# Decoder layer: when two accumulators are zeroed in device memory

## The chip, the cores and the metric

The kernel runs on one core of one Trainium2 chip. The metric is the device time of one execution in microseconds (us). The core has five engines with an instruction stream each: TensorE (PE), VectorE (DVE), ScalarE (ACT), GpSimd (POOL) and SyncE (SP). SP computes nothing here: it waits on semaphores and issues transfers (DMAs).

## The reference, cut to what matters

One decoder layer on x of shape (4, 512, 256), with a layer norm behind each of three blocks:

```python
x = _layernorm(x + attn(x))            # gated linear attention, 16 heads of 16
x = _layernorm(x + xattn(x, ctx, idx)) # each query sees up to 3 keys: idx-2 .. idx
x = _layernorm(x + ffn(x))             # shared MLP + 64 experts, top 8 of 64 per token
```

In the last block each token's row is sent to 8 experts, each expert multiplies its rows in blocks of 128, and the weighted results are added up per token: `out = routed + shared`.

## The kernel before, in words

The first half of the kernel (up to some 500 us) goes over the four batches of 512 tokens; the second half (from there to some 940 us) goes over blocks of expert rows, and a short end normalises and stores.

**The batch half is a software pipeline written out by hand.** Each engine runs `body(c, a, b)` in the order of `batches` (L323): `body(0, None, None)`, `body(1, 0, None)`, then a loop of two turns `body(b + 2, b + 1, b)` for b = 0 and 1, then `body(None, 3, 2)` and `body(None, None, 3)`. In one turn, batch c has its inputs projected (`project_in`, PE L570 and L574 into PSUM, ACT L1005 and L1006 read them), batch a finishes the first attention and builds its table of keys, and batch b goes through the second attention, the router and the shared MLP. The batch inputs have one buffer each: xT (x transposed), ctxT, seg, xb.

The second attention of batch b in one turn: PE makes the queries (L658); DVE reduces 128 products for each of four tiles of 128 tokens with the key rows gathered before (L1314, some 30 us in a turn); DVE forms the logits (L1329 to L1335, tile lg); ACT takes the exponential (L1056, tile ex); DVE normalises it (L1340 to L1342, tiles den and at); POOL and DVE weigh the latents (L1786, L1349, L1357, tiles p and cl); PE transposes and multiplies (L679, L688). Later in the turn PE makes the router logits (L705), DVE chooses the experts, and POOL sends the rows of that batch to the experts (`dispatch`, L1795, 32 indirect DMAs from a software queue).

ACT's order in a turn (L1109) has `inputs(project_in, 0)`, that is the two evictions L1005 and L1006 of batch c's first tile, in front of `second(softmax)`, the exponential L1056 of batch b.

**What SP does in the batch half.** After the constant loads it runs, in program order: `next_x(1)`, `keys(0)`, `next_rest(1)`; then the padding rows of the experts (L435, `expert_rows<-pad`, 64 experts by 128 rows of 1284 bytes, 10.3 MB); then, at L437 to L439, the zeros of the second and third accumulator (`acc<-zero`, two DMAs of 2048 rows of 1 KB each, 2 MB apiece); then the loop. In turn b of the loop it does

- `next_x(b + 2)`: waits until PE has done every `project_in` of the batch before (semaphore pe_in), then loads xT (L360);
- `keys(b + 1)`: waits for POOL's rotated keys (po_rope) and for the key differences of the batch before (po_D), then writes three shifted copies of them into the key table (L402) and one row more (L406);
- `next_rest(b + 2)`: loads ctxT, seg and xb;
- `sums(b)`: four waits on dv_acc, each with one store of 128 KB into the first accumulator (L429).

Behind the loop come `keys(3)`, the load of the first 16 experts' weights (L450, L451), `sums(2)`, and the block table of the second half. POOL's `gather` (L1751) waits until the key table has landed (st_tab). All of SP's DMAs go through one hardware queue (q1); POOL's indirect ones go through a software queue (q0).

**Who needs the zeros.** The second and third accumulator (acc is one tensor in device memory of three parts) are first touched by POOL's scatter-adds (L1845) in the second half. SP waits at L463 for st_pad to count the padding rows and both zero DMAs, ahead of its first load of expert rows (L475).

Of the kernel before, what the change touches and what calls it, by code (L numbers as in the profile page):

```python
# [36 lines left out]
P = 128  # L37
B, S, C = 4, 512, 256
NT = S // P
# [18 lines left out]
NACC = 3  # L58
# [12 lines left out]
def decoder_layer(nc, a_in):  # L71
    ctx = ExitStack()
    with ctx:
        part = [ctx]

        def sb(name, shape, dt=F32):
            return part[-1].enter_context(nc.sbuf_tensor(name, shape, dt))

        def sem(name):
            return ctx.enter_context(nc.semaphore(name))  # L80

        def dram(name, shape, dt=F32):
# [6 lines left out]
        acc = [acc_all[i * RA:(i + 1) * RA, :] for i in range(NACC)]  # L89
# [38 lines left out]
        zero = sb("zero", [P, 512])  # L128
# [145 lines left out]
        ld_w0, ld_bg, ld_wc, ld_w1, ld_w2, ld_in, st_fill, st_pad, st_blk, ld_tab, w_ld, ld_x, gath, disp, disp2 = (  # L274
            sem(s) for s in ("ld_w0", "ld_bg", "ld_wc", "ld_w1", "ld_w2", "ld_in", "st_fill", "st_pad", "st_blk", "ld_tab", "w_ld", "ld_x", "gath", "disp", "disp2"))
# [15 lines left out]
        def n(b, per, c):  # L291

            return b * per + (c + CREDIT)
# [23 lines left out]
        def queries_of(c, a):  # L317

            _, early, _ = parts(None, a if c is not None else None, None)
            _, ahead, _ = parts(None, a if c is None else None, None)  # L320
            return early, ahead
# [28 lines left out]
        def _(sp):  # L350
            def hold():

                sp.sem_inc(sm["held"], 1)
# [41 lines left out]
            def keys(a):  # L395

                sp.wait_ge(sm["po_rope"], n(a, 1, 1))
                hold()
                sp.wait_ge(sm["po_D"], n(a, 1, 0))
                hold()  # L400
                for j in range(WIN):
                    sp.dma_start(table[j:j + LK, j * KD:(j + 1) * KD].rearrange("(t p) k -> p t k", p=P),  # L402
                                 kcs[:]).then_inc(sm["st_tab"], 16)
                sp.wait_ge(sm["ac_mean"], n(a, 1, 1))
                hold()
                sp.dma_start(table[LK + 2:LK + 3, :].rearrange("o (j k) -> (o j) k", j=WIN)[:, 0:LAT],  # L406
                             mrow[:]).then_inc(sm["st_tab"], 16)

            def next_x(c):
                sp.wait_ge(sm["pe_in"], n(c, 2 * NT, 0))  # L410
                hold()
                load_x(c)

            def next_rest(c):

                sp.wait_ge(sm["pe_kcat"], n(c, 1, 0))
                hold()
                sp.wait_ge(sm["po_mask"], n(c, 1, 0))
                hold()
                sp.wait_ge(sm["dv_x1p"], n(c, NT, 0))  # L420
                hold()
                load_rest(c)

            def sums(b):

                for t in range(NT):
                    sp.wait_ge(sm["dv_acc"], n(b, NT, t + 1))
                    hold()
                    sp.dma_start(acc[0][bass.ds(b * S + t * P, P), :], ac0[:, t, :]).then_inc(sm["st_acc"], 16)  # L429
# [4 lines left out]

            sp.dma_start(rows.rearrange("(e r) c -> r e c", e=E)[0:P],  # L435
                         pad[:].unsqueeze(1).broadcast_to([P, E, XW])).then_inc(st_pad, 16)
            for i in range(1, NACC):  # L437
                sp.dma_start(acc[i][0:B * S, :].rearrange("(t p) c -> p t c", p=P),
                             zero[:, 0:C].unsqueeze(1).broadcast_to([P, B * NT, C])).then_inc(st_pad, 16)  # L439
            with sp.Fori(0, B - 2) as b:  # L440
                next_x(b + 2)
                keys(b + 1)
                next_rest(b + 2)
                sums(b)
            keys(B - 1)

            sp.sem_inc(w_ld, 32 * (RING - 1))
# [1229 lines left out]
        def _(po):  # L1677
# [133 lines left out]
            def body(c, a, b):  # L1811
                _, first, second = parts(c, a, b)
                po.sem_clear(sm["po_own"])
                count[0] = 0
                if c is None and a is None:
                    return alone(b)
                for t in range(NT):
                    second(weigh, t)
                first(keys)
                first(residual)  # L1820
                first(windows)
                if b is None:
                    first(gather)
                first(norm1)
                second(norm2, FIRST)
                if b is not None:
                    first(gather)
                second(norm2, REST)
                first(differences)
                second(dispatch, ALL if c is not None else FIRST)  # L1830
# [108 lines left out]
```

## Time and profile before

| what | us |
|---|---|
| median of 3 runs | 975.21 |
| the 3 runs | 973.79, 975.21, 981.12 |
| the profiled execution's own time | 978.03 |
| its span in the trace | 976.2 |

Device time is that of one execution; the span is what the trace covers of it, from the first to the last instruction. All times "at" are us from the span's start. Busy time by engine in the span: PE 819.1 us (84%), POOL 535.8, DVE 519.8, ACT 296.3. An average over the span mixes the two halves, so the prediction reads the batch half turn by turn. Mean granted TensorE clock: 0.919 of full speed.

### The profile page before, as it was taken

How to read it: one execution, taken by the hardware profiler on the slowest of the kernel's cores; microseconds unless marked ns; L12 is line 12 of the kernel's file. 1: busy time of each engine (PE TensorE's matmuls, PEld its weight loads, DVE VectorE, ACT ScalarE, POOL GpSimd, SP SyncE). 2: the span in 40 equal slices, each digit the busy share in tenths (PEclk: the TensorE clock that was granted, in tenths of full speed). 3: DMA queues.
4: the chain of work that ended last, by engine and by line, in shares of the span. 5: the costliest groups of instructions: out<-in, count | busy, mean ns of one | idle time of the engine just before them, and what ended most of it. 6: DMA issues, size and time to landing. Idle time of an engine off the chain costs nothing.

```text
span 976.2 us, 16912 instructions
## 1 busy us (share of the span) xinstructions
PE 819.1 (84%) x3643; PEld 573.9 (59%) x3644; DVE 519.8 (53%) x2625; ACT 296.3 (30%) x763; POOL 535.8 (55%) x512
## 2 busy tenths in 40 slices
PE   5869789897989498577659999999999998999940
PEld 2544456555755475355437777777677775777730
DVE  2255775797579848965713343343334342434326
ACT  2332132213321211011124444444344442444413
POOL 1430086377737763853735666666466654565644
PEclk9979898998999699877779999999899998999985
DMA  8659712240313126720346789988789897688767
GB/s 240 159 158 270 243 33 76 75 159 34 101 45 140 54 66 248 244 95 27 131 128 110 139 187 214 222 195 201 178 181 209 179 196 174 131 181 172 119 155 251
DMA packets 109648, 149.38 MB, mean 153 GB/s; under 512 B 14304, under 2 KB 89033, under 8 KB 109417
## 3 DMA queue, kind: packets, MB, share of 16 engines
q1 hardware_dynamic: 78025, 102.36, 36.3%
q0 software_dynamic: 31008, 46.09, 24.4%
q10 hardware_dynamic: 576, 0.52, 0.2%
q8 instruction: 11, 0.18, 0.1%
q14 instruction: 28, 0.23, 0.1%
HBM read 83.94 MB, written 64.99 MB: 153 GB/s over the span
## 4 chain that ended last, share of the span: by engine, by line
PE 50%; DVE 17%; issue 14%; POOL 8%; DMA 5%; SPq 4%; ACT 1%; ACTq 0%; DVEq 0%; POOLq 0%
PE bank L900 16%; PE bank L920 13%; POOL expert_rows L1795 5%; PE bank L688 4%; DVE p L1314 3%; DMA xg<-expert_rows 3%; PE bank L893 3%; PE bank L913 3%; PE bank L570 3%; PE bank L679 2%; DVE cl L1357 1%; PE bank L629 1%; DVE g L1390 1%; DMA fc<-acc 1%; PE bank L705 1%
## 5 line engine op out<-in xcount | busy, mean ns | idle before, releaser
L1845 POOL DMA_INDIRECT acc<-ye,tw x164 | 255.8, 1560 | 184.6 <-ACT ye L1176 119.5
L900 PE MATMUL bank<-wgu,xgT 128*128 x672 | 216.4, 466 | 0.0
L1795 POOL DMA_INDIRECT expert_rows<-stg,slot x128 | 125.7, 982 | 96.6 <-DVE slot L1434 57.9
L920 PE MATMUL bank<-wd,hT 88*128 x656 | 158.5, 385 | 0.0
L900 PEld LDWEIGHTS bank<-wgu,xgT 128*128 128x128 f32 x672 | 123.3, 194 | 55.1 <-issue 3.0
L920 PEld LDWEIGHTS bank<-wd,hT 88*128 88x128 f32 x656 | 120.0, 193 | 13.7
L1625 DVE TENSOR_TENSOR hh<-sg,bank 128x176 f32<-128x176 f32 x166 | 56.0, 337 | 131.0 <-ACT sg L1169 131.0
L1630 DVE COPY hT<-bank 88x256 f32<-88x256 f32 x166 | 62.6, 415 | 106.1 <-PE bank L913 106.0
L1314 DVE CUSTOM_DVE_ANT_0 p<-bank,dj 128x128 f32<-128x128 f32 x496 | 106.4, 285 | 10.4 <-PE bank L658 10.3
L1169 ACT ACTIVATE sg<-bank 128x176 f32<-128x176 f32 x166 | 52.6, 317 | 170.5 <-PE bank L900 170.5
L1176 ACT ACTIVATE ye<-bank,tw 128x256 f32<-128x256 f32 x164 | 77.4, 473 | 72.2 <-PE bank L920 37.2
L570 PE MATMUL bank<-wcat,xT 128*128 128x512 f32 x128 | 63.9, 635 | 12.4 <-ACT wkc L975 6.4
L1786 POOL TENSOR_TENSOR p<-at,dj 128x1024 f32<-128x1024 f32 x16 | 36.1, 2269 | 65.7 <-DVE at L1342 58.2
L893 PE MATMUL bank<-ident,xg 128*128 128x128 f32 x336 | 53.4, 278 | 18.2 <-DMA xg<-expert_rows 18.0
L893 PEld LDWEIGHTS bank<-ident,xg 128*128 128x128 f32 x336 | 41.7, 142 | 43.7 <-DMA xg<-expert_rows 23.2
L688 PE MATMUL bank<-wo,cT 128*128 128x256 f32 x256 | 60.6, 391 | 2.7 <-issue 1.4
L1164 ACT ACTIVATE xgT<-bank 128x256 f32<-128x256 f32 x168 | 56.1, 381 | 17.2 <-PE bank L893 17.1
L658 PE MATMUL bank<-mabs,qcT 96*128 96x512 f32 x112 | 54.9, 616 | 5.1 <-DVE ac L1446 2.8
L688 PEld LDWEIGHTS bank<-wo,cT 128*128 128x128 f32 x256 | 49.1, 197 | 11.0 <-issue 3.0
L679 PE MATMUL bank<-ident,cl 128*128 128x128 f32 x128 | 22.9, 338 | 35.8 <-DVE cl L1357 34.3
L913 PE MATMUL bank<-ident,hh 128*88 128x128 f32 x332 | 51.1, 275 | 0.1
L570 PEld LDWEIGHTS bank<-wcat,xT 128*128 128x128 f32 x128 | 24.5, 206 | 41.9 <-issue 39.4
(247 smaller groups left out, 1076.1 us busy)
## 6 DMA issues: line engine op xcount, KB each, us to landing
xg<-expert_rows SPq DMA_DIRECT2D x170, 160.5 KB, 2.4
wgu<-in_wgu SPq DMA_DIRECT2D x48, 352.0 KB
expert_rows<-pad SPq DMA_DIRECT2D x1, 10272.0 KB, 44.5
wd<-in_wd SPq DMA_DIRECT2D x48, 176.0 KB
wgu<-in_wgu SPq DMA_DIRECT2D x1, 5632.0 KB
acc<-zero SPq DMA_DIRECT2D x2, 2048.0 KB, 34.6
key_table<-kcs SPq DMA_DIRECT2D x12, 256.0 KB
wd<-in_wd SPq DMA_DIRECT2D x1, 2816.0 KB
```

Of the source, the lines that this page charges most:

```text
L570: last = mm(bk[:, :], xT[:, k, t * P:(t + 1) * P], wcat[:, k, w0:w0 + 2 * C], start=(k == 0), stop=(bk is ab and k == KC - 1))
L688: mm(use[3][:, 0:C], cT[t % 2][:, i, :], wo2[:, i, :], start=(i == 0), stop=False)
L893: last = tr(bank[2 + u % 2][:, k * P:(k + 1) * P], xg[u][:, k * P:(k + 1) * P], ident[:])
L900: last = mm(bank[u % 2][:, 0:2 * I_R], xgT[u][:, k, :], wgu[:, place[u], k, :].rearrange("p o i -> p (o i)"), start=(k == 0), stop=(k == K ...
L913: last = tr(bank[4 + u % 2][0:IH, i * P:(i + 1) * P], hh[u % 2][:, i * IH:(i + 1) * IH], ident[:])
L920: last = mm(bank[6 + u % 2][:, 0:C], hT[u % 2][:, i, :], wd[:, place[u], i, :].rearrange("p o c -> p (o c)"), start=(i == 0), stop=(i == 1))
L1164: f(xgT[u][:], bank[2 + u % 2][:, 0:C].rearrange("p (k t) -> p k t", k=KC), ACT.Copy).then_inc(me["ac_xT"][u], 1)
L1176: f(ye[u][:], bank[6 + u % 2][:, 0:C], ACT.Copy, scale=tw[u][:, 1:2]).then_inc(me["ac_y"][u], 1)
L1314: last = v.tensor_tensor_reduce(out=out[:, g % 2, 2 * h + j, :], in0=(use or (X0, X1, X2, X3)[g])[:, h * KD:(h + 1) * KD], in1=dj[:, t, j, :],
L1630: v.tensor_copy(hT[u % 2][:], bank[4 + u % 2][0:IH, 0:2 * P].rearrange("p (i t) -> p i t", i=2)).then_inc(me["dv_hT"][u], 1)
L1795: g.indirect_dma_start(rows, bass.IndirectOffsetOnAxis(ap=slot[:, t, i:i + 1], axis=0), stg[:, t, :], None).then_inc(disp if t < NT // 2 e ...
L1845: g.indirect_dma_start(acc_all, bass.IndirectOffsetOnAxis(ap=tw[u][:, 0:1].bitcast(I32), axis=0), ye[u][:], None, compute_op=ALU.add).then ...
```

## The change

The loop that issues the two zero DMAs moves down in SP's program: from between the padding rows and the loop over the batches to between that loop and `keys(B - 1)`. The statement itself, its sizes, its semaphore and the wait for it stay.

```diff
             sp.dma_start(rows.rearrange("(e r) c -> r e c", e=E)[0:P],
                          pad[:].unsqueeze(1).broadcast_to([P, E, XW])).then_inc(st_pad, 16)
-            for i in range(1, NACC):
-                sp.dma_start(acc[i][0:B * S, :].rearrange("(t p) c -> p t c", p=P),
-                             zero[:, 0:C].unsqueeze(1).broadcast_to([P, B * NT, C])).then_inc(st_pad, 16)
             with sp.Fori(0, B - 2) as b:
                 next_x(b + 2)
                 keys(b + 1)
                 next_rest(b + 2)
                 sums(b)
+            for i in range(1, NACC):
+                sp.dma_start(acc[i][0:B * S, :].rearrange("(t p) c -> p t c", p=P),
+                             zero[:, 0:C].unsqueeze(1).broadcast_to([P, B * NT, C])).then_inc(st_pad, 16)
             keys(B - 1)
```

## Rows read from the trace of the kernel before

**Rows 1.** The page's chain that ended last: share of the span by engine.
```profile
PE 50%; DVE 17%; issue 14%; POOL 8%; DMA 5%; SPq 4%; ACT 1%; ACTq 0%; DVEq 0%; POOLq 0%
```
**Rows 2.** POOL's timeline, first weighing of each turn: start, us, instruction, [idle before <-releaser].
```profile
122.73 4.80 POOL L1786 TENSOR_TENSOR p<-at,dj 128x1024 f32<-128x1024 f32 x2 [54.34 <-DVE at L1342]
...
225.84 4.79 POOL L1786 TENSOR_TENSOR p<-at,dj 128x1024 f32<-128x1024 f32 x2 [2.21 <-DVE at L1342]
...
327.65 4.79 POOL L1786 TENSOR_TENSOR p<-at,dj 128x1024 f32<-128x1024 f32 x2 [1.69 <-DVE at L1342]
```
**Rows 3.** DVE's timeline, first turn of the loop, around the exponential.
```profile
115.38 0.36 DVE L1335 TENSOR_TENSOR lg<-lg,mx 128x192 f32<-128x192 f32 x1
...
121.30 0.37 DVE L1340 TENSOR_REDUCE den<-ex 128x64 f32<-128x192 f32 x1 [5.10 <-ACT ex L1056]
```
**Rows 4.** ACT's timeline, first turn: the eviction in front of the exponential.
```profile
120.36 0.38 ACT L1005 ACTIVATE gate<-bank 128x256 f32<-128x256 f32 x1 [8.66 <-PE bank L574]
```
**Rows 5.** PE's timeline, first turn and the stretch ahead of it.
```profile
89.19 1.88 PE L570 MATMUL bank<-wcat,xT 128*128 128x512 f32 x4
...
109.49 1.85 PE L612 MATMUL bank<-nd,qT 128*128 128x8 f32 x16
116.35 3.75 PE L570 MATMUL bank<-wcat,xT 128*128 128x512 f32 x4 [5.01 <-DMA xT<-in_xT]
```
**Rows 6.** SP's timeline: start, us until the sequencer is past the issue, DMA, count.
```profile
59.70 0.51 SPq L435 DMA_DIRECT2D expert_rows<-pad  x1
60.25 43.79 SPq L438 DMA_DIRECT2D acc<-zero  x2
104.51 4.76 SPq L360 DMA_DIRECT2D xT<-in_xT  x1
...
285.69 11.77 SPq L429 DMA_DIRECT2D acc<-ac  x4
344.28 1.53 SPq L402 DMA_DIRECT2D key_table<-kcs  x3
```
**Rows 7.** The lines L435, L438 (two rows) and L360 by themselves.
```profile
DMA to landing us min/median/max: 44.5/44.5/44.5
...
L438 SPq DMA_DIRECT2D acc<-zero x2: 9298/21875/34452, 60.2 to 94.7; - x2
...
DMA to landing us min/median/max: 20.1/34.6/49.2
...
DMA to landing us min/median/max: 3.3/3.9/11.6
```
**Rows 8.** Stretch: its us, busy of PE, PEld, DVE, ACT, POOL, clock, DMA share, GB/s.
```profile
104.00:106.00 2.00, 2.00 (x6) 0.76 (x5) 2.00 (x21) 0.00 (x0) 0.00 (x0) 1.00 1.10 389
```
**Rows 9.** Timelines of PE, ACT and DVE, second turn, around the exponential.
```profile
219.38 1.96 PE L570 MATMUL bank<-wcat,xT 128*128 128x512 f32 x4
...
221.77 0.38 ACT L1006 ACTIVATE vs<-bank 128x256 f32<-128x256 f32 x1
...
223.56 0.36 DVE L1335 TENSOR_TENSOR lg<-lg,mx 128x192 f32<-128x192 f32 x1
...
224.40 0.37 DVE L1340 TENSOR_REDUCE den<-ex 128x64 f32<-128x192 f32 x1
```
**Rows 10.** The chain in order of time: router logits of the first and second turn.
```profile
162.49 3.32 PE bank L705 x16
...
265.90 1.75 PE bank L705 x16
```
**Rows 11.** PE's timeline: first transposes of the latents, first and second turn.
```profile
128.66 1.09 PE L679 MATMUL bank<-ident,cl 128*128 128x128 f32 x8 [2.69 <-DVE cl L1357]
...
231.77 1.97 PE L679 MATMUL bank<-ident,cl 128*128 128x128 f32 x8 [5.05 <-DVE cl L1357]
```
**Rows 12.** POOL's timeline: the last batch's first gather of keys.
```profile
357.06 1.13 POOL L1751 DMA_INDIRECT kg<-key_table,idx  x1
```
**Rows 13.** Stretch of 10 us beside the load of the expert weights, columns as in rows 8.
```profile
390.00:400.00 10.00, 9.27 (x34) 5.48 (x33) 9.97 (x85) 1.55 (x5) 7.67 (x8) 1.00 0.85 248
```

## Prediction

> **What bounds the kernel now.** I read the chain that ended last first: by engine, half of it is PE and only 5% DMA [rows 1], so moving 4 MB of zeros can matter only where a transfer sits on the path for a moment. The chain in order of time is of little help in the first turn of the loop, since there it follows POOL back into one long idle time. POOL's own timeline says what that was: 54.34 us until DVE's `at` [rows 2]. So I followed `at` back, engine by engine.
>
> DVE finished the logits `lg` at 115.38 + 0.36 = 115.74, and then sat idle for 5.10 us until ACT's exponential [rows 3]. The exponential needs nothing but `lg`. But ACT works in order, and the two evictions of batch 2's first tile stand in front of it; the first of these came only at 120.36, after 8.66 us of waiting for PE's projection [rows 4]. PE in turn was through with its work for the batch before at 109.49 + 1.85 = 111.34 and waited 5.01 us for xT, the transposed input of batch 2 [rows 5]. So a load was late, and the lateness went PE, ACT, DVE, POOL.
>
> Why was it late? SP's timeline: it issued the padding rows at 59.70 and then was held for 43.79 us in the issue of the two zero DMAs; only at 104.51 did it come to xT, which took it another 4.76 us to issue [rows 6]. xT landed 11.6 us after its issue began (the largest of four, the others some 3.3 to 3.9 [rows 7]), at 116.1, just ahead of PE's start at 116.35. The padding had landed by 104.2 (59.70 + 44.5), and yet the transfers moved 389 GB/s from 104 to 106 [rows 6 to 8]: that was zeros. They stood in front of xT twice, in SP's program and in the queue. In the second turn no bulk transfer stands there, and DVE goes from the start of `lg` to the start of `den` in 224.40 - 223.56 = 0.84 us [rows 9].
>
> **The change part by part.** *Removed from behind the padding rows: two DMAs, 43.79 us of SP's time, and 4.19 MB in the queue.* SP then goes from the padding rows straight to `next_x(2)`. Its wait there is for PE's last projection of batch 1, which ends at 89.19 + 1.88 = 91.07 [rows 5]; so xT is issued at 91.1 instead of 104.5. The padding rows are still in front of it: they land at 59.70 + 44.5 = 104.2 [rows 6, 7]. When does xT land? From below, 91.1 + 3.3 = 94.4, as if the queue were empty. From above, behind all the padding and then with the longest landing that an xT had, 104.2 + 11.6 = 115.8. That 11.6 was measured with the zeros in front, so I take what is nearest, a plain load behind the padding: 104.2 + 3.9 = 108.1. The issue itself may be held, as the zeros' was until 94.7 [rows 7]; that is still long before 104.
>
> How early must it be? In the second turn it takes 221.77 + 0.38 - 219.38 = 2.77 us from PE's first projection matmul to the end of ACT's second eviction [rows 9]. ACT is free in time if that ends by 115.74, so xT may come as late as 112.97. At 108.1 it has 4.9 us to spare, and PE, free at 111.34, waits for it no longer. The next to be late is then `lg` itself, on DVE, as in the second turn.
>
> *First term.* From `lg` to `den` took 121.30 - 115.38 = 5.92 us in the first turn [rows 3] and 0.84 in the second [rows 9]: 5.08 us go.
>
> *Second term, the clock behind it.* From the first weighing on POOL to that of the next turn it was 225.84 - 122.73 = 103.11 us, and then 327.65 - 225.84 = 101.81 [rows 2]: the first turn is 1.30 longer also behind the stall. I see one reason for it: 16 matmuls of the router logits took 3.32 us in the first turn and 1.75 in the second [rows 10], the one at half clock (1.2 GHz), the other at 2.4. After the stall PE's clock had fallen: four matmuls took 3.75 us at 116.35 where the like take 1.88 [rows 5]. With PE's idle time gone, the first turn gets the shape of the second. But the shape of the second has a cost of its own: its first transposes of the latents follow 5.05 us of idle time and take 1.97 us, in the first turn 2.69 and 1.09 [rows 11]. So this term lies between a loss of 0.88 (those transposes slow, the logits slow still) and a gain of 1.30 (all as in the second turn). Being nearer to the second turn, I take half of the gain, 0.65.
>
> *Added behind the loop: the same two DMAs, ahead of `keys(3)`.* The last four stores of `sums(1)` end at 285.69 + 11.77 = 297.46 [rows 6], or 291.7 with everything 5.7 us earlier. Price of the issue: from below, as the padding rows' 0.51; from above, both again 43.79, though 34.45 of that was the first one's wait behind the padding [rows 6, 7]. The nearest is the second one's 9.30, since only zeros are in front of it. SP is free by about 302, and at the worst by 335.5; `keys(3)` is not ready before 344.28 - 5.7 = 338.6 [rows 6]. Price of the transfer: 4.19 MB at 389 GB/s is 10.8 us [rows 8]; at the worst the first one's 49.2 and the second one's 20.1 behind an issue 34.5 later, so 55 us in all [rows 7], which ends at 346.5. The key table, issued at 338.6, would then land a few us behind that, and POOL's gather of it starts at 357.06 - 5.7 = 351.4 [rows 12]. So at every bound the cover holds, if barely at the last: cost 0. If it did not hold, each us over 351.4 would delay POOL's gather by as much. The wait for st_pad comes only ahead of the expert half, and nothing is late there.
>
> The Trainium skill speaks against such a move: "DMA: Bandwidth & Descriptors", section "Rules for kernel authors", says to issue a DMA early, compute, and wait for it late. By that rule alone the old place is the better one, and the sum would be 0 or a loss. The rows show what the early issue costs here, a load queued behind it [rows 5, 6]; and in the new place the wait is still far off.
>
> *Sum.* 5.08 + 0.65 = 5.7 us less: the profiled execution's 978.03 becomes 972.3. Its own time is 2.8 above the median of 975.21, and around its span of 976.2 lie 1.8 us that don't change. The forecast for the median is 975.21 - 5.7 = 969.5. Its own range is 5.08 - 0.88 = 4.2 to 6.4 less, so 968.8 to 971.0, and the runs' own spread (973.79 to 981.12) on top.
>
> **Rivals.** *A: the padding rows alone hold xT.* They are 10.3 of the 14.5 MB, and xT's issue comes while they run. For it: the upper bound of 115.8. Against: the queue still moved zeros at 389 GB/s after 104 [rows 8], so the padding was out of the way by then. If xT came at 116 as before, nothing would be won: 975.2. It decides from a landing later than 112.97 on; each us beyond is a us of the gain lost.
>
> *B, the other side: the zeros crowd out the dispatch of batch 1.* POOL issues that batch's 32 scatter DMAs in the stretch in which SP stores `sums(1)` and behind it, so the zeros now run beside most of them. If the software queue stood still while the zeros pass, POOL would be up to 10.8 us late; it has 1.69 us to spare ahead of its next weighing [rows 2], so 9.1 us would come onto the path. Net of 5.7, that is 3.4 slower: 978.6. It decides from a hold-up of 1.69 + 5.7 = 7.4 us on. Against it: beside the load of the expert weights, with a DMA share of 0.85 and 248 GB/s, POOL still issued 8 dispatch DMAs in 10 us, at 7.67 / 8 = 0.96 us each [rows 13], which is their length elsewhere too. For it: those are loads, the zeros are writes like the dispatch itself, and no row shows both at once.
>
> The Trainium skill, "DMA: Bandwidth & Descriptors", section "Issuing engines are not separate DMA queues", says that DMAs from different issuers run on the same 16 engines and interleave. By it the dispatch's transfers would be stretched, and B could come in part. POOL's pace beside the weights says that its issue does not wait for them [rows 13].
>
> *C: the change doesn't do what it says.* SP could come to xT no sooner if its wait for PE were the later one. It isn't: 91.07 against 104.51.
>
> **How the numbers follow.** Forecast 0.80, A 0.11, B 0.06, all else (a further fall of the clock, a stall moved in the expert half) 0.03. About 1% of the time, 9.75 us, is what a measurement of this kernel can tell from no change. The forecast, A and B all lie within it, so the same gets 0.90. Faster by more would need the gain and 4 us of lucky clock or run spread: 0.06. Slower by more would need B at three times its net price: 0.04. The range goes from 965.0 (the forecast's low end less some 4 us of run spread) to 977.0, which takes in A with 1.8 us of spread and leaves out B.
>
> **What would show it.** In the profile after: SP past the padding at 60.2 and xT issued near 91; no wait of PE for xT in the first turn; `lg` to `den` in under 1 us near 115; POOL's first weighing near 117.6 instead of 122.73; the turn behind it nearer to 101.8 than to 103.1; the zeros issued near 292, with SP idle again ahead of `keys(3)`; POOL's dispatch DMAs of batch 1 still at 0.96 us each; the last gather near 351.4. The prediction is wrong if PE still waits for xT (A), if POOL's weighing of the third turn waits for its own dispatch (B), or if the 5 us are won in the first turn and lost again ahead of the expert half.

## The result and the profile after

The changed kernel ran in 970.46 us (median of 6 runs, 963.58 to 972.57) against 977.57 for the kernel before (6 runs): a ratio of 0.9931, 95% interval 0.9904 to 0.9958. Two more measurements of the changed kernel, in later runs beside the kernel before, gave 0.9946 (0.9925 to 0.9967) and 0.9944 (0.9922 to 0.9967). By these ratios 5.3 to 6.7 of some 975 us were won. The forecast was 5.7 us and 969.5. That 970.46 lies so near to 969.5 is in part luck: the forecast was reckoned from the 975.21 of the first three runs, and against the 977.57 of all six the two medians differ by 7.1.

The profiled execution after took 963.58 us, 14.5 less than the one before, far more than the medians differ. Where that comes from is read in two parts: up to SP's first load of expert rows, and from there on.

SP's timeline after (start, us until the sequencer is past the issue, DMA, count; to be set against [rows 6]), and below it the landing times of the four xT loads:

```profile
61.27 0.51 SPq L435 DMA_DIRECT2D expert_rows<-pad  x1
93.21 2.04 SPq L360 DMA_DIRECT2D xT<-in_xT  x1
...
281.18 11.77 SPq L429 DMA_DIRECT2D acc<-ac  x4
293.16 2.95 SPq L443 DMA_DIRECT2D acc<-zero  x2
339.77 1.54 SPq L402 DMA_DIRECT2D key_table<-kcs  x3
...
498.13 21.15 SPq L475 DMA_DIRECT2D xg<-expert_rows  x12
...
928.53 0.39 SPq L503 DMA_DIRECT2D fa<-acc  x1
```
```profile
DMA to landing us min/median/max: 3.3/3.7/12.8
```

xT is issued 31.9 us behind the padding instead of 44.8, and lands 12.8 later, at 106.0. The first turn of the loop on PE, ACT and DVE after (against [rows 3 to 5]):

```profile
111.39 1.85 PE L612 MATMUL bank<-nd,qT 128*128 128x8 f32 x16
113.10 1.96 PE L570 MATMUL bank<-wcat,xT 128*128 128x512 f32 x4
```
```profile
115.21 0.38 ACT L1005 ACTIVATE gate<-bank 128x256 f32<-128x256 f32 x1 [1.62 <-PE bank L574]
```
```profile
117.28 0.36 DVE L1335 TENSOR_TENSOR lg<-lg,mx 128x192 f32<-128x192 f32 x1
...
118.13 0.37 DVE L1340 TENSOR_REDUCE den<-ex 128x64 f32<-128x192 f32 x1
```

PE goes from one batch to the other without a wait; four matmuls take 1.96 us and not 3.75 (granted clock 1.00 from 113 to 115, 0.50 from 116.4 to 120 before); ACT's evictions are done at 115.87, ahead of `lg` at 117.64; `lg` to `den` is 0.85 us where it was 5.92. (All of the first turn stands 1.9 us later than before, `lg` at 117.28 and not 115.38. Over all the profiles of this study it lies between 114.5 and 117.3, in no order of the edits: the start has this spread.)

POOL after, the first weighing of each turn and the last gather [rows 2, 12], and one dispatch DMA beside the zeros:

```profile
119.56 4.80 POOL L1786 TENSOR_TENSOR p<-at,dj 128x1024 f32<-128x1024 f32 x2 [49.60 <-DVE at L1342]
...
221.47 4.79 POOL L1786 TENSOR_TENSOR p<-at,dj 128x1024 f32<-128x1024 f32 x2 [2.21 <-DVE at L1342]
...
301.42 0.96 POOL L1795 DMA_INDIRECT expert_rows<-stg,slot  x1 [0.30 <-issue]
...
323.15 4.79 POOL L1786 TENSOR_TENSOR p<-at,dj 128x1024 f32<-128x1024 f32 x2 [1.69 <-DVE at L1342]
...
352.51 1.12 POOL L1751 DMA_INDIRECT kg<-key_table,idx  x1
```

The turns take 101.91 and 101.68 us (before: 103.11 and 101.81). The first one is 1.20 shorter, and the chain in order of time shows where: at the router logits, which took 3.32 us at a granted clock of 0.50 and now take 1.85 [rows 10].

```profile
159.25 1.85 PE bank L705 x16
```

From POOL's first weighing to these logits it is 39.69 us (before: 39.76), from their end to the next first weighing 60.37 (before: 60.03). So no other part of the turn became shorter.

**Where the rest of the 14.5 us went.** From `lg` of the first turn to the first load of expert rows it was 502.77 - 115.38 = 387.39 us and is 498.13 - 117.28 = 380.85: 6.54 us won, all that the change can touch. From that load to the first load of the accumulators it was 440.09 (SP's L503 stood at 942.86) and is 928.53 - 498.13 = 430.40: another 9.7 us that the change has no hand in, as the experiments below show. Both together, less the 1.9 of the start, make 14.3 of the span's 14.5.

### The profile page after: what moved, and what is told of

Same layout as the page of the kernel before. It is cut to its first block, busy times and chain, and to the rows that moved or that the text cites. A ratio compares the mean times of both kernels' runs of the same rounds, so it can differ in the third digit from the quotient of the medians.

```text
span 961.7 us, 16912 instructions
## 1 busy us (share of the span) xinstructions
PE 810.9 (84%) x3643; PEld 569.4 (59%) x3644; DVE 520.1 (54%) x2625; ACT 296.3 (31%) x763; POOL 537.0 (56%) x512
## 4 chain that ended last, share of the span: by engine, by line
PE 55%; DVE 16%; issue 13%; POOL 7%; DMA 4%; SPq 2%; ACT 1%; ACTq 0%; DVEq 0%; POOLq 0%
PE bank L900 18%; PE bank L920 13%; PE bank L688 6%; POOL expert_rows L1795 5%; PE bank L893 4%; DVE p L1314 4%; PE bank L913 3%; PE bank L570 3%; PE bank L679 2%; DMA xg<-expert_rows 2%; PE bank L629 1%; DMA acc<-ye,tw 1%; DVE cl L1357 1%; DVE g L1390 1%; PE bank L690 1%
## 5 line engine op out<-in xcount | busy, mean ns | idle before, releaser
L920 PE MATMUL bank<-wd,hT 88*128 x656 | 155.2, 379 | 0.0
L920 PEld LDWEIGHTS bank<-wd,hT 88*128 88x128 f32 x656 | 118.0, 190 | 12.9
L1314 DVE CUSTOM_DVE_ANT_0 p<-bank,dj 128x128 f32<-128x128 f32 x496 | 106.5, 288 | 10.5 <-PE bank L658 10.3
L716 PE MATMUL bank<-sgu,x2T 128*128 128x352 f32 x128 | 48.6, 530 | 0.0
## 6 DMA issues: line engine op xcount, KB each, us to landing
expert_rows<-pad SPq DMA_DIRECT2D x1, 10272.0 KB, 43.6
```

Source lines behind the costliest of these rows:

```text
L920: last = mm(bank[6 + u % 2][:, 0:C], hT[u % 2][:, i, :], wd[:, place[u], i, :].rearrange("p o c -> p (o c)"), start=(i == 0), stop=(i == 1))
L1314: last = v.tensor_tensor_reduce(out=out[:, g % 2, 2 * h + j, :], in0=(use or (X0, X1, X2, X3)[g])[:, h * KD:(h + 1) * KD], in1=dj[:, t, j, :],
```

## The experiments

The times are ratios to the kernel before on the same chip. "Stretch" is the time from `lg` of the first turn to the first load of expert rows, "expert half" that from there to the first load of the accumulators, both of one profiled execution.

| run | ratio (95%) | lg to den, us | stretch, us | expert half, us |
|---|---|---|---|---|
| before | 1 | 5.92 | 387.39 | 440.09 |
| changed | 0.9931 (0.9904 to 0.9958) | 0.85 | 380.85 | 430.40 |
| zeros behind xT | 0.9942 (0.9920 to 0.9964) | 0.85 | 379.31 | 439.67 |
| late xT | 0.9985 (0.9961 to 1.0008) | 6.08 | 387.66 | 437.68 |
| exponential first | 0.9966 (0.9938 to 0.9994) | 0.85 | 383.58 | 436.41 |
| zeros four times | 1.0015 (0.9981 to 1.0048) | 0.85 | 386.36 | 436.62 |
| zeros from POOL | 0.9969 (0.9943 to 0.9995) | 3.73 | 387.46 | 435.67 |
| changed, exponential first | 0.9907 (0.9877 to 0.9938) | 0.85 | 381.03 | 436.86 |
| changed, padding behind xT | 0.9923 (0.9895 to 0.9951) | 0.85 | 379.79 | 437.30 |
| changed, again | 0.9946 (0.9925 to 0.9967) | 0.85 | 380.76 | 440.42 |
| changed, both of these edits | 0.9904 (0.9886 to 0.9921) | 0.85 | 381.00 | 436.72 |
| changed, exponential first, again | 0.9943 (0.9916 to 0.9969) | 0.84 | 380.69 | 436.73 |
| changed, a third time | 0.9944 (0.9922 to 0.9967) | 0.85 | 380.98 | 439.62 |

**Zeros in the old stretch, but behind xT.** Is it the bytes, or their place in front of xT? The edit is shown against the kernel before; SP's loop is written out for it.

```diff
+next_x(0 + 2)
 for i in range(1, NACC):
     sp.dma_start(acc[i][0:B * S, :]...)
-with sp.Fori(0, B - 2) as b:
-    next_x(b + 2)
-    ...
+keys(0 + 1); next_rest(0 + 2); sums(0)
+next_x(1 + 2); keys(1 + 1); next_rest(1 + 2); sums(1)
```

> The loop of SP over the batches is written out, and the two zero DMAs stand in the first turn, right behind the load of xT for batch 2. So they are issued at about 95 us, in the old stretch, but no longer in front of xT. My theory (the zeros cost time only because xT was queued behind them): xT lands at about 106 us as with the change, lg to den takes 0.84 us in the first turn, the batch half ends as with the change, and the time is 5 to 7 us below the kernel before. Rival 1 (the 4 MB themselves disturb the first turn, or their late place helps the expert half): most of the gain is gone, the time is within 2 us of the kernel before, and lg to den may still be short.

Measured: 0.9942, 5.7 us of 975.38, and the whole gain is there. SP's timeline and DVE's:

```profile
90.29 2.65 SPq L360 DMA_DIRECT2D xT<-in_xT  x1
92.99 11.03 SPq L439 DMA_DIRECT2D acc<-zero  x2
```
```profile
114.50 0.36 DVE L1338 TENSOR_TENSOR lg<-lg,mx 128x192 f32<-128x192 f32 x1
115.35 0.37 DVE L1343 TENSOR_REDUCE den<-ex 128x64 f32<-128x192 f32 x1
```

The zeros run at 93 us, in the same part of the program as before the change, and cost nothing once xT is in front of them. The late place is not what helps.

**The changed kernel with xT held back.** The reverse: a late xT without zeros.

```diff
+sp.wait_ge(sm["dv_ttr"], n(0, 16, 15))
 with sp.Fori(0, B - 2) as b:
```

> The changed kernel, with one wait more: SP loads xT for batch 2 only when DVE is through with 15 of its 16 groups of products of batch 0 (some 114 us), so xT lands at about 118 us with no zeros in front of it. My theory: PE waits some 5 us for xT again, lg to den takes 6 to 8 us, and the gain is gone: within 2 us of the kernel before, on either side. Rival 1 (the zeros' traffic and not the late xT): 5 to 7 us faster than the kernel before, as with the change.

Measured: 0.9985, not told apart from the kernel before. PE and DVE:

```profile
117.73 3.75 PE L571 MATMUL bank<-wcat,xT 128*128 128x512 f32 x4 [5.16 <-DMA xT<-in_xT]
```
```profile
122.67 0.37 DVE L1341 TENSOR_REDUCE den<-ex 128x64 f32<-128x192 f32 x1 [5.25 <-ACT ex L1057]
```

PE's wait is back (5.16 us), its half clock behind it too (3.75 us for four matmuls, granted clock 0.50), and DVE's wait for ACT (5.25 us). These three come from the late load alone. So does a longer turn behind them: the router logits take 3.30 us in the chain again, and the first turn 103.29 us (first weighings at 124.10 and 227.39). Over all 13 profiles of the study the first turn takes 102.49 to 104.18 us in the four in which PE waits for xT, and 101.81 to 102.26 in the nine in which it does not.

**The kernel before, with ACT's exponential first.** Does the late load reach the path through ACT's order?

```diff
-inputs(project_in, 0)
 second(softmax)
+inputs(project_in, 0)
```

> The kernel before, its zeros in the old place and xT as late as ever (116 us), but ACT takes the exponential of the second attention in front of the two evictions of the next batch's first tile. My theory (the late xT costs time only through ACT's order): PE still waits some 5 us for xT, but lg to den takes 0.84 us in the first turn, and the time is 3 to 6 us below the kernel before; in the other turns the evictions come some 3 us later at no cost. Rival 2 (the late xT reaches the path through PE or DVE too, whatever ACT's order): less than 1 us is won, and DVE or PE waits for the late projections right behind.

Measured: 0.9966, that is 3.3 us, within the expected 3 to 6. PE still waits, DVE's `den` no longer does, and a part of the wait turns up behind, at DVE's use of the projections:

```profile
114.56 3.75 PE L570 MATMUL bank<-wcat,xT 128*128 128x512 f32 x4 [3.84 <-DMA xT<-in_xT]
```
```profile
115.61 0.37 DVE L1340 TENSOR_REDUCE den<-ex 128x64 f32<-128x192 f32 x1
...
121.24 0.69 DVE L1260 SCALAR_TENSOR_TENSOR qk<-gate,bank 128x512 f32<-128x512 f32 x1 [3.02 <-PE bank L570]
```

The stretch is 383.58 us: 3.8 of the 6.5 us are won without touching a DMA. So ACT's order carried most of the late load to the path, and the rest came another way.

**Four times the zeros in the new place.** How deep is the cover, and does the dispatch suffer?

```diff
 for i in range(1, NACC):
     sp.dma_start(acc[i][0:B * S, :]...)
+for i in range(6):
+    sp.dma_start(spare[i * B * S:(i + 1) * B * S, :]...)
 keys(B - 1)
```

> The changed kernel with six more DMAs of zeros like the two, into a spare tensor, right behind them: 16.8 MB instead of 4.2 in the new place. My theory (in the new place the cover is large: SP idles until about 340 us, the queue is free until the last key table, and POOL's issue of the dispatch doesn't wait for the transfers): POOL's dispatch DMAs of batch 1 stay at 0.96 us each and its weighing in the third turn still waits for DVE; the transfers last until some 350 us, so the last key table lands behind them and the last gather starts 1 to 6 us later; the time is 1 to 6 us above the changed kernel's. Rival B of the prediction (the zeros crowd out the dispatch): its DMAs take longer than 0.96 us each, the weighing of the third turn waits for POOL, and the time is 10 us or more above the changed kernel's.

Measured: 1.0015, 7 to 8 us above the changed kernel's three ratios, more than the 1 to 6 expected; by the stretch, 386.36 - 380.85 = 5.5. POOL's timeline, then a stretch of 5 us near the end of the transfers (last number: GB/s):

```profile
301.41 0.96 POOL L1799 DMA_INDIRECT expert_rows<-stg,slot  x1 [0.30 <-issue]
...
320.63 4.79 POOL L1790 TENSOR_TENSOR p<-at,dj 128x1024 f32<-128x1024 f32 x2 [1.69 <-DVE at L1346]
...
357.67 1.11 POOL L1755 DMA_INDIRECT kg<-key_table,idx  x1 [7.91 <-DMA key_table<-mrow]
```
```profile
350.00:355.00 5.00, 5.00 (x28) 4.15 (x29) 1.69 (x7) 1.64 (x4) 0.00 (x0) 1.00 0.96 301
```

Rival B falls: beside some 340 GB/s POOL issues its dispatch at the old pace and still waits 1.69 us for DVE in the third turn. What breaks is the other bound of the prediction, the key table behind the zeros. The last gather waits 7.91 us for it and starts, reckoned from `lg`, 7.4 us later than in the changed kernel (242.64 against 235.23), not 1 to 6. So the cover is there, and it ends between 4 and 17 MB. What the expectation left out is SP: it was held in the issue of the six DMAs until 342.6, and then in that of the key table for 8.48 us, where the changed kernel's took 1.54.

**The zeros from POOL's queue, in the old stretch.** Would another queue do as well as another place? The waits that count these two DMAs move with them (not shown in the cut).

```diff
 first(differences)
+if b is None and a is not None:
+    for i in range(1, NACC):
+        g.dma_start(acc[i][0:B * S, :]...).then_inc(disp2, 16)
```

> The zeros are issued in the old stretch, but by POOL (at about 70 us, behind its key differences, where it idles until about 120 us anyway) on the software queue, so they are neither in SP's program nor in SP's queue in front of xT; they still share the 16 DMA engines with the padding rows. My theory (what counts is the order in front of xT, not the bytes moved meanwhile): SP issues xT at about 91 us, it lands ahead of 113 us though somewhat later than with the change (108 to 112 instead of 106), PE does not wait for it, lg to den takes 0.84 us in the first turn, and the time is 4 to 7 us below the kernel before. Rival 1 (the bytes hold up xT whichever queue they are in): xT lands at about 115 us, PE waits again, and less than 2 us is won.

Here my expectation failed. SP, PE and DVE, and a stretch of 4 us (last numbers: DMA share and GB/s):

```profile
92.55 12.12 SPq L360 DMA_DIRECT2D xT<-in_xT  x1
```
```profile
115.59 3.56 PE L567 MATMUL bank<-wcat,xT 128*128 128x512 f32 x4 [3.02 <-DMA xT<-in_xT]
```
```profile
120.33 0.37 DVE L1337 TENSOR_REDUCE den<-ex 128x64 f32<-128x192 f32 x1 [2.91 <-ACT ex L1053]
```
```profile
82.00:86.00 4.00, 3.53 (x14) 1.86 (x13) 0.69 (x1) 1.64 (x3) 0.00 (x0) 1.00 1.04 403
```

SP comes to xT as early as with the change, but is then held for 12.12 us in its issue, and PE starts on xT only at 115.59, after 3.02 us of waiting. The zeros were issued at 69.2 and 70.5. From 75 to 92.5 the software queue moved all their 4.19 MB and the hardware queue, where the padding stood, 2.27 MB; after that the software queue moved none. So the zeros overtook padding that had been issued before them; the padding landed after 53.7 us instead of the changed kernel's 43.6, and xT behind it. It is not the place in SP's queue alone: bytes that the 16 engines move ahead of xT count, through either queue.

`lg` to `den` is 3.73 us, 2.2 less than before, and yet the stretch is 387.46, as before. What was won at xT was lost later: at the last gather this profile is still 1.9 us ahead, reckoned from `lg` (239.75 against 241.68). The gain went where PE's granted clock was 0.50 and had been 1.00 before: 16 matmuls of L685 took 5.14 us in the chain instead of 3.46, which makes the first turn 104.18 us (121.77 to 225.95), 1.1 more than before; and behind the last gather, at 369, six matmuls of L665 took 5.43 us instead of 2.79 (L668 before). Why the clock fell there, this run does not show. The 12 runs gave 0.9969 (0.9943 to 0.9995), some 3 us less than before, so part of the gain may be there. That xT is late again, as rival 1 said, is shown; its price, less than 2 us won, is not decided.

**The padding behind xT, and the exponential first, on top of the change.** Two separate edits; the second is the one shown above for the kernel before.

```diff
+next_x(0 + 2)
 sp.dma_start(rows...[0:P], pad[:]...).then_inc(st_pad, 16)
+keys(0 + 1); next_rest(0 + 2); sums(0)
 ...
```

> The changed kernel with the padding rows moved too: they are issued in the first turn behind the load of xT for batch 2 instead of in front of it, so the queue is empty when xT is issued at about 91 us and xT lands at about 95. My theory (behind the padding alone xT is already in time): the time is within 1.5 us of the changed kernel's, lg to den takes 0.84 us; the padding ends at about 132 us, ahead of the key table. Rival A of the prediction (the padding rows still hold xT): 2 us or more below the changed kernel.

> The changed kernel with ACT's exponential in front of the evictions as well. My theory (both edits remove the same wait): nothing is added, the time is within 1.5 us of the changed kernel's, and lg to den takes 0.84 us in each turn as before. Rival 2 (the order of ACT costs something of its own): 2 us or more below the changed kernel.

The padding moved: 0.9923, stretch 379.79 against 380.85. xT landed some 4 us after its issue at 91.2, 16 us before PE could use it, and the stretch is no more than 1.1 us shorter. Even that is hardly the padding's: up to `sums(2)`, SP's last four stores before the block table, the two kernels differ by 0.3 us (264.83 against 265.09 from `lg`), and the rest lies behind it, where the run with the zeros behind xT, its padding in front of xT, is as short (98.02 us; this one 98.06; changed 99.46). Rival A falls. The exponential first: 0.9907, but the stretch is 381.03, no shorter than with the change. Time and profile do not agree; the next four runs ask which of them holds.

> The changed kernel once more, without an edit, beside the kernel before and the next one on the same chip, to see the spread of what the change cannot touch. My theory (the batch half is 4 to 7 us shorter from lg of the first turn to the first load of expert rows, some 381 us instead of 387, and the rest of a difference between two profiles is spread of the expert half): that stretch is 380 to 382 us again, the expert half is 435 to 440 us as in most profiles and not the 430.4 of the first profile of the changed kernel, and the ratio to the kernel before is 0.992 to 0.996. Rival 3 (the late zeros help the expert half): the expert half is again some 8 us shorter than in the kernel before, and the ratio 0.985 to 0.990.

> The changed kernel with ACT's exponential in front of the evictions and with the padding rows behind xT, the two edits that looked best by their times. My theory (the wait is gone already; both times were spread): within 1.5 us of the changed kernel run beside it. Rival 2 (they add something): 2 us or more below it.

> The changed kernel with ACT's exponential in front of the evictions, once more, beside the changed kernel on the same chip: its ratio to the kernel before was 0.9907, and that with the padding moved as well 0.9904, against 0.9931 and 0.9946 for the changed kernel. My theory (spread; the batch half is no shorter in the profile): within 2 us of the changed kernel beside it, and from lg of the first turn to the first load of expert rows 380 to 382 us. Rival 2 (ACT's order is worth something by itself): 3 us or more below the changed kernel.

> The changed kernel, the partner of the run above: a ratio of 0.992 to 0.996 to the kernel before, an expert half between 430 and 441 us.

The changed kernel gave 0.9946 and 0.9944, stretches of 380.76 and 380.98, and expert halves of 440.42 and 439.62 us, the first a little above what I had written. So the 430.40 of its first profile was spread and no effect of the late zeros: rival 3 falls. With the exponential first, the same kernel that had 0.9907 came out at 0.9943 beside the changed kernel's 0.9944: nothing added. Both edits together gave 0.9904 against 0.9946 beside it, with intervals that just miss each other and a stretch of 381.00, no shorter. By its single time that is the fastest kernel of the study, some 4 us ahead of the changed one; but one of its two edits fell back to nothing when it was repeated, and no stretch that its edits touch shows the gain. It was not repeated, so whether it is faster stays open.

## Why the prediction was right, and where it was off

- *What bounds.* The chain xT, PE, ACT, DVE, POOL was read rightly: holding xT back brings all of its waits again, putting xT in front of the zeros removes them, and ACT's order alone accounts for 3.8 of 6.5 us.
- *When xT lands.* 106.0, where 108.1 was taken (bounds 94.4 and 115.8); needed at 113.1, so with 7 us to spare. Issued at 93.21, it did come as soon as PE let SP go, which settles C.
- *First term*, 5.08 us: 5.92 - 0.85 = 5.07.
- *Second term*, 0.65 us taken between -0.88 and 1.30: 103.11 - 101.91 = 1.20, nearly the upper end. The logits came back to full clock (1.85 us; with xT held back they took 3.30 again); the first transposes behind PE's longer idle time did go slow, 1.97 us as in the second turn, and the turn is no longer for it. Taking half was too cautious. This is the term that was mis-sized, by 0.55 us.
- *The cost of the new place*, 0: right, with a wrong size inside. SP was held for 2.95 us by the two zero DMAs, not 9.30: in the old place padding still stood in front of them. The transfer took 21.8 us from the first issue (its second DMA landed 21.4 after its own), not 10.8; the prediction gave the zeros the engines' whole 389 GB/s, but the dispatch ran beside them (337 GB/s for both from 300 to 302, with a DMA share of 1.03). It ended near 315, 25 us ahead of the key table.
- *The sum.* 5.7 us forecast, 4.2 to 6.4 as its own range; the stretch gives 6.5, a little above that, the three ratios 5.3 to 6.7. The profile's own 14.5 would have misled in the other direction: 9.7 of it is spread of the expert half.
- *The rivals.* A (padding) and B (dispatch) were each tried alone and fell. What the prediction had only in part, though its number did not need the rest, is the reason that xT was late: it spoke of zeros standing in front of it in SP's program and in the queue. The zeros from POOL stood in neither, and PE waited 3.02 us for xT all the same.

The rule weighed in the prediction is to issue a DMA early and wait for it late (the Trainium skill, "DMA: Bandwidth & Descriptors", "Rules for kernel authors"). Taken alone it had given 0 or a loss, and 5.3 to 6.7 us were won. Yet the early issue by itself is not what cost: the zeros did no harm early, at 93 us, once a load with a nearer due time was ahead of them. The other one is that DMAs of all issuers run on the same 16 engines and interleave (the Trainium skill, "DMA: Bandwidth & Descriptors", "Issuing engines are not separate DMA queues"). The run with the zeros on POOL's queue agrees: 403 GB/s while both ran, and the padding's landing put off from 43.6 to 53.7 us. I had used it against the dispatch, where it cost no time, and not for xT, where it mattered.

## What to carry to other kernels

Order bulk transfers by when they are needed: 4 MB with 400 us to spare cost 5 to 7 us only because a half-megabyte load with 20 us to spare was behind them. Another queue was no full remedy: with it PE still waited 3.02 us. A late load reaches the path through whatever stands behind its consumer in program order; look there for a second remedy that needs no DMA moved. And compare profiles over the stretch that an edit can touch: here two executions differed by 9.7 us in a half that the edit left alone.

## What the runs showed of the hardware that was not expected

- The more stands ahead in its queue, the longer SP is held in an issue: 34.45 us and 9.30 us for the two zero DMAs behind the padding [rows 7], 6.04 to 10.06 us for each of six more behind 4 MB of zeros, 2.51 us for the second of two where nothing but the first stood in front, 0.33 us for xT into an empty queue (the padding moved behind it), and 12.12 us for xT behind padding that zeros of the other queue had slowed.
- POOL's issue of dispatch DMAs, 0.96 us each, did not lengthen beside 340 GB/s of other transfers.
- Zeros issued 9 us after 10.5 MB of padding (the page's 10272 KB), but on the other queue, were through before it: while both were under way, from 75 to 92.5, the engines moved 4.19 MB for the one queue and 2.27 MB for the other.
